# Gathering x1 rows of 64 values in place of keys and values, in a fused spectral convolution and sampled attention

## The chip, the cores and the metric

One core of one Trainium2 chip runs the whole program in one launch. The metric is the time of the program on the device in microseconds; of a kernel the median of several runs is given. One further execution was recorded by the hardware profiler.

## The reference

The input x is (8, 64, 256, 256): batch, channels, rows, columns. All data are float32. Two layers are computed, one behind the other:

```python
x = x + _L0_conv_ref(_gn(x), w1, w2)                                # layer 0: spectral convolution
x = x + _L1_conv_ref(_gn(x), Wq, bq, Wk, bk, Wv, bv, Wo, bo)        # layer 1: sampled attention

Q, K, V = conv1x1(x, Wq, bq), conv1x1(x, Wk, bk), conv1x1(x, Wv, bv)   # layer 1, x normalised
off = conv1x1(Q, Wo, bo)                                            # 4 pairs of offsets per pixel
rx = clip(gx + off[:, :, 0], 0, W - 1).astype(int)                  # 4 positions per pixel
ry = clip(gy + off[:, :, 1], 0, H - 1).astype(int)
Kg, Vg = K and V at (ry, rx)
attn = sigmoid(einsum('bchw,bcrhw->brhw', Q, Kg) / 8)
out = einsum('brhw,bcrhw->bchw', attn, Vg)
```

`_gn` normalises groups of two channels over the whole image. Layer 0 takes a two-dimensional cosine transform, keeps 64 x 32 modes, mixes the channels in each mode and transforms back. The result of layer 0 with its residual is called x1. For each pixel, layer 1 fetches the keys and values of four pixels whose place is known only from the data.

## The kernel before

The program walks through the eight images of the batch (below: batches). Layer 0 of batch 0 is done first, alone; then, while layer 1 of a batch runs, layer 0 of the next one is done beside it. Batch 7 has no work beside it.

Layer 1 works on groups of 512 pixels, 128 groups a batch and 1024 in all. Pixel number p x 4 + j of a group sits on partition p. There is a table in device memory with one row per pixel, 64 keys and 64 values (512 B); two such tables alternate. For each group:

- PE, `front` (L642): four products give 64 query values and 8 offsets per pixel (`ps_qo<-wqo,xg`).
- DVE, `front` (L860): eight small steps turn offsets into positions; the last one (L883) writes `idx`.
- POOL, `gather` (L506, L514): 16 indirect DMAs, each of 128 rows, one row per partition, into one of five buffers of `rows`. In every eighth group POOL does 14; the other two columns are fetched row by row by SP and ACT (`take_rows`, L355, L371), spread over the seven groups before.
- ACT, `attend` (L1117): copies the query to `ps_a` (the copy `ps_a<-qs`), later the sigmoid (L1124).
- DVE, `attend` (L911): product with the keys (L921), sum over channels (L925), product with the values (L927), sum over the four samples (L930, `ysum`).
- PE, `finish` (L662, L669): four transposes of `ysum` to `ps_y`; DVE, `finish` (L933, L936): adds `ps_y` to x1; SP stores it.

The engines take the work in slots, one per group, written out eight at a time (`slots`, L121; one turn is eight slots, u = 0 to 7). In slot G, PE does `front` of group G + 1, `finish` of G - 2 and a piece of layer 0 for the next batch; DVE does `front` of G + 1, its share of the piece (`prepare`), `finish` of G - 2 and `attend` of G - 1; ACT in the same order, with three quarters of its row loads inside `prepare` and the last one between the query copy and the sigmoid. All engines only wait for semaphores; nothing reorders the work at run time.

A batch has four quarters of 32 slots, by the piece of layer 0 in them: A (`slot_a`) the row transform, B (`slot_b`) the column transform and the mixing of channels (L552, L575, L565), C (`slot_c`) the way back to planes and x1, D (`slot_d`) the products of keys and values for the next table: `kv` on PE (L613, L620), `keep_kv` on DVE (L804) and on ACT (L1086), which stores 1 MB per slot for four groups. SP loads the x1 groups for it (`load_groups`, L403), each when PE has finished the slot two before. Behind quarters A and C stand a sum of statistics (`statistic`) and small products; behind C `normalised_weights` (L638) folds the normalisation into the weights of key, value, query and offset, and ACT copies them to `wkv` and `wqo` (L1099). In batch 0 the same four pieces run in front of all groups.

POOL and the row loads of SP and ACT begin a batch when its table is complete (`table_complete`, L349). A gather also waits for its positions (`idx_ready`) and for its buffer (`pv_done`).

Of the kernel before, what the change touches and what calls it, by code (L numbers as in the profile page):

```python
# [40 lines left out]
P = 128  # L41
# [3 lines left out]
R = 4  # L45
# [11 lines left out]
KV = 2 * C  # L57
QO = C + 2 * R
# [122 lines left out]
def spectral_conv_and_sampled_attention(nc, x, w1, w2, Wq, bq, Wk, bk, Wv, bv, Wo, bo, consts, out):  # L181
    ctx = ExitStack()
    with ctx:
# [11 lines left out]
        tab = [nc.dram_tensor(f"kv_rows{i}", (H * W, KV), F32, kind="Internal").ap() for i in range(2)]  # L195
# [19 lines left out]
        waug = sb("waug", [C + 1, KV + QO])  # L215
        norm = sb("norm", [C + 1, C + 1])
        wkv = sb("wkv", [C + 1, KV])
# [3 lines left out]
        qs = sb("qs", [P, RR, J * C])  # L221
# [5 lines left out]
        rows = sb("rows", [P, RR + 1, NG, KV])  # L227
# [7 lines left out]
        prod = sb("prod", [P, NG, C])  # L235
        pv = prod
        ysum = sb("ysum", [P, J, C])
# [12 lines left out]
        kvs = sb("kvs", [P, 2, 4, J * KV])  # L250
        Us = kvs[:, 0, 0:2, 0:W]
# [26 lines left out]
        q = ps_a[:, 0:J * C]  # L278
        attn = ps_a[:, J * C:J * C + NG]
# [22 lines left out]
        q_staged = sem("q_staged")  # L302
        pv_done = sem("pv_done")
# [26 lines left out]
        kv_ready = sem("kv_ready")  # L330
        kv_copied = sem("kv_copied")
        kv_stored = sems("kv_stored", 2)
# [16 lines left out]
        def table_complete(eng, b):  # L349
            stored = value(eng, 16 * (SEG // 2) * (b + 1))  # L350
            lead(eng)
            for k in range(2):
                eng.wait_ge(kv_stored[k], stored)

        def take_rows(eng, engine, which, landed, G, u, par, piece=0, pieces=1):  # L355
# [13 lines left out]
            for k, pixel in enumerate(picked):  # L369
                p = a + k  # L370
                eng.dma_start(rows[p:p + 1, RR, HELPED + which, :], tab[par][bass.ds(pixel, 1), :]).then_inc(landed, 16)  # L371
# [5 lines left out]
        def _(sp):  # L377
# [25 lines left out]
            def load_groups(n, s, u):  # L403

                at_least(sp, kv_ready, GROUPS * n + 4 * s - 4)
# [99 lines left out]
        def _(pool):  # L505
            def gather(G, u, par):  # L506
# [21 lines left out]
        def _(pe):  # L528
# [4 lines left out]
            def rowdct(n, s, u):  # L533
                k = SEG * n + s
                at_least(pe, t1_written, k - 1)
                at_least(pe, kv_copied, GROUPS * n)
# [76 lines left out]
            def kv(n, s, u):  # L613
                pe.wait_ge(xd_loaded[u % 2], 16 * (SEG // 2 * n + uses(s, u, 2)))
                for i in range(4):

                    at_least(pe, kv_copied, GROUPS * n + 4 * s + i - 1)
                    px = xd[:, u % 2, i, :].rearrange("c (p j) -> c j p", j=J)
                    for j in range(J):
                        last = mm_(ps_b[i % 2][:, KV * j:KV * (j + 1)], px[:, j, :], wkv[:, :], start=True, stop=True)  # L620
                    last.then_inc(kv_ready, 1)
# [597 lines left out]
```

## Time and profile before

| | before |
|---|---|
| median of 3 runs | 20927.14 us |
| lowest and highest run | 20927.01 and 20927.93 us |
| profiled execution | 20946.57 us |
| its span, first to last instruction | 20944.8 us |
| POOL busy | 15247.6 us, 73% |
| DVE busy | 10195.7 us, 49% |
| PE busy (products) | 8751.8 us, 42% |
| ACT busy | 1647.7 us, 8% |

A share is that of the span. Instructions that only issue a DMA or read a register are not counted as busy, so ACT and SP, which issue many single-row loads, are occupied for longer than the table says. TensorE's granted clock is at full speed in the first slice of the page and at half in the others. DMA engines moved 117 GB/s in the mean.

### The profile page before, as it was taken

Reading aid. Unit: us, or ns where it says so; the run is one execution under the profiler, and the core shown is the slowest. Engines: PE = TensorE matmul, PEld = TensorE weight load, DVE = VectorE, ACT = ScalarE, POOL = GpSimd, SP = SyncE. Lnnn points to the kernel's source line nnn. Section 1 sums busy time; section 2 is a strip of 40 time slices with the busy share of each in tenths; the row PEclk is TensorE's granted clock in tenths of the full one; section 3 lists DMA queues with packets and bytes.
Section 4 is the critical chain, followed back from the end, with each engine's and each line's share of the span. In section 5 each row is a group of like instructions: output and inputs, shape, how many; then the busy total and the mean of one; then the engine's idle time right before and its main releaser. Section 6 shows DMA issues by size and latency. Waiting matters only on the chain.

```text
span 20944.8 us, 290552 instructions
## 1 busy us (share of the span) xinstructions
PE 8751.8 (42%) x46598; PEld 7966.8 (38%) x46598; DVE 10195.7 (49%) x17651; ACT 1647.7 (8%) x5619; POOL 15247.6 (73%) x16132
## 2 busy tenths in 40 slices
PE   8635353453534435354443534435343453521111
PEld 8634243442534334343343524435243342511111
DVE  2444554445544455445554455544555445544444
ACT  1000000000000000000000000000000000000000
POOL 0477777777777777777777777777777777777777
PEclk9555555555555555555555555555555555555555
DMA  8446454554536545374443745446454564532222
GB/s 165 148 102 121 121 147 111 110 117 125 149 100 114 121 129 143 97 118 119 136 135 97 121 120 139 125 101 119 124 144 114 109 119 121 149 80 67 69 68 65
DMA packets 2191706, 2450.47 MB, mean 117 GB/s; under 512 B 1399312, under 2 KB 1432080, under 8 KB 2189968
## 3 DMA queue, kind: packets, MB, share of 16 engines
q1 hardware_dynamic: 1469072, 965.58, 22.3%
q0 software_dynamic: 516096, 1058.00, 20.8%
q10 hardware_dynamic: 204800, 411.14, 5.5%
q14 instruction: 1553, 12.72, 0.2%
q8 instruction: 185, 3.03, 0.1%
HBM read 1896.45 MB, written 536.87 MB: 116 GB/s over the span
## 4 chain that ended last, share of the span: by engine, by line
POOL 72%; issue 23%; PE 3%; POOLq 1%; DVE 0%; DMA 0%; ACTq 0%; ACT 0%; SPq 0%; DVEq 0%
POOL rows L514 72%; PE ps_b L620 1%; PE ps_b L565 1%; PE ps_b L543 1%; POOLq L171 0%; PE ps_b L603 0%; POOLq L178 0%; PE ps_b L552 0%; PE ps_b L593 0%; ACTq L371 0%; DMA rows<-kv_rows,idx 0%; ACTq L366 0%; ACT T1s L999 0%; POOLq L128 0%; DMA x<-x1o 0%
## 5 line engine op out<-in xcount | busy, mean ns | idle before, releaser
L514 POOL DMA_INDIRECT rows<-kv_rows,idx x16128 | 15247.4, 945 | 5684.3 <-issue 4916.6
L669 PE MATMUL ps_y<-cst,ysum 128*64 128x128 f32 x4096 | 1058.6, 414 | 11608.5 <-DVE ysum L930 6601.6
L669 PEld LDWEIGHTS ps_y<-cst,ysum 128*64 128x64 f32 x4096 | 551.7, 158 | 11863.8 <-issue 11788.1
L921 DVE TENSOR_TENSOR prod<-rows,ps_a 128x1024 f32<-128x1024 f32 x1024 | 1249.8, 1221 | 7097.7 <-DMA rows<-kv_rows,idx 5676.2
L648 PE MATMUL ps_qo<-wqo,xg 65*128 65x72 f32 x8192 | 2119.3, 439 | 12.6 <-ACT wqo L999 7.4
L648 PEld LDWEIGHTS ps_qo<-wqo,xg 65*128 65x128 f32 x8192 | 2002.5, 329 | 170.6 <-issue 159.8
L620 PE MATMUL ps_b<-wkv,xd 65*128 65x128 f32 x8192 | 1953.5, 440 | 0.6 <-DMA xd<-x 0.6
L930 DVE TENSOR_REDUCE ysum<-prod 128x256 f32<-128x1024 f32 x1024 | 1930.0, 1885 | 35.0
L620 PEld LDWEIGHTS ps_b<-wkv,xd 65*128 65x128 f32 x8192 | 1934.3, 329 | 8.9 <-DMA xd<-x 0.6
L565 PE MATMUL ps_b<-xds,wm 128*64 128x2 f32 x16384 | 1843.2, 249 | 0.4
L565 PEld LDWEIGHTS ps_b<-xds,wm 128*64 128x64 f32 x16384 | 1822.4, 203 | 50.1 <-issue 50.1
L927 DVE TENSOR_TENSOR prod<-rows,ps_a 128x1024 f32<-128x1024 f32 x1024 | 1250.7, 1221 | 795.2 <-ACT ps_a L1124 791.4
L808 DVE COPY kvs<-ps_b 128x512 f32<-128x512 f32 x1024 | 707.9, 691 | 1206.5 <-PE ps_b L620 1184.6
L925 DVE TENSOR_REDUCE score<-prod 128x16 f32<-128x1024 f32 x1024 | 1248.9, 1220 | 35.0
L936 DVE TENSOR_TENSOR xg<-ps_y,xg 64x512 f32<-64x512 f32 x1024 | 1083.2, 1058 | 60.8 <-DVE bn L767 48.3
L543 PEld LDWEIGHTS ps_b<-cst,xa 128*128 128x128 f32 x4096 | 900.9, 333 | 38.7 <-issue 18.3
L543 PE MATMUL ps_b<-cst,xa 128*128 128x64 f32 x4096 | 897.7, 415 | 27.6 <-DMA xa<-in_x 27.6
L999 ACT ACTIVATE ps_a<-qs 128x256 f32<-128x256 f32 x1024 | 410.4, 401 | 3259.3 <-issue 2546.0
L999 ACT ACTIVATE qs<-ps_qo 128x256 f32<-128x256 f32 x1024 | 390.2, 381 | 3330.9 <-DVE pos L869 2610.6
L794 DVE TENSOR_TENSOR x1o<-ps_b,xa 128x512 f32<-128x512 f32 x512 | 329.5, 685 | 580.0 <-PE ps_b L603 578.4
L1124 ACT ACTIVATE ps_a<-score 128x16 f32<-128x16 f32 x1024 | 191.8, 187 | 5306.0 <-DVE score L925 4304.2
L603 PE MATMUL ps_b<-kvs,cst 64*128 64x256 f32 x2048 | 538.0, 645 | 64.9 <-ACT kvs L999 62.8
(90 smaller groups left out, 5023.0 us busy)
## 6 DMA issues: line engine op xcount, KB each, us to landing
xa<-in_x SPq DMA_DIRECT2D x512, 512.0 KB
wm<-in_L_conv_weights SPq DMA_DIRECT2D x256, 1024.0 KB
kv_rows<-kvs ACTq DMA_DIRECT2D x256, 1024.0 KB
rows<-kv_rows SPq DMA_DIRECT2D x16384, 0.5 KB
rows<-kv_rows ACTq DMA_DIRECT2D x16384, 0.5 KB
rows<-kv_rows,idx POOLq DMA_INDIRECT x16128
x<-x1o ACTq DMA_DIRECT2D x256, 512.0 KB
xg<-x SPq DMA_DIRECT2D x1024, 128.0 KB, 3.0
```

The costliest lines, as they stand in the source:

```text
L514: nc.gpsimd.indirect_dma_start(out=rows[:, v, k, :], out_offset=None, in_=tab[par], in_offset=bass.IndirectOffsetOnAxis(ap=idx[:, u % RR, ...
L543: last = mm_(T[:, v, i, :], xa[:, u % RP, i, a:a + P], Dr[:, j, :], start=(j == 0), stop=(j == 1))
L565: last = mm_(ps_b[1][0:C, 2 * kw:2 * kw + 2], wm[:, u // 2 % 2, :, MODES * (u % 2) + kw], xds[:, u % 2, kw, :], start=True, stop=True)
L620: last = mm_(ps_b[i % 2][:, KV * j:KV * (j + 1)], px[:, j, :], wkv[:, :], start=True, stop=True)
L648: last = mm_(ps_qo[u % 2][:, QO * j:QO * (j + 1)], px[:, j, :], wqo[:, par, :], start=True, stop=True)
L669: last = nc.tensor.transpose(ps_y[0:C, P * j:P * (j + 1)], ysum[:, j, :], ident)
L921: v_.tensor_tensor(prod[:, :, :].rearrange("p (j r) c -> p j r c", j=J), rows[:, v, :, 0:C].rearrange("p (j r) c -> p j r c", j=J), q_px, ...
L925: v_.tensor_reduce(score[:, :], prod[:, :, :], axis=AX.X, op=ALU.add).then_inc(score_ready, 1)
L927: v_.tensor_tensor(pv[:, :, :], rows[:, v, :, C:KV], attn.unsqueeze(2).broadcast_to([P, NG, C]), op=ALU.mult).then_inc(pv_done, 1)
L930: v_.tensor_reduce(ysum[:, :, :], pv[:, :, :].rearrange("p (j r) c -> p j c r", j=J), axis=AX.X, op=ALU.add)\
L936: v_.tensor_tensor(x1_px, ps_y[0:C, :].rearrange("c (j p) -> c j p", j=J), x1_px, op=ALU.add)\
L999: return nc.scalar.activation(o, i, ACT.Copy)
```

## The change

The table holds x1 itself, one row of 64 values (256 B) per pixel, not keys and values. Keys and values are linear in x1, so the rest follows by algebra:

- The key weights go into the query product. `normalised_weights` makes the product of the normalised query weights and key weights once per batch (`qkT`), and `wqo` then gives 65 query values per pixel (64 for the channels of x1, one for the constant) and 8 offsets. `CA` is 65, `QO` 73.
- The gathered rows get a 65th column that is set to 1 once at the start, so all of DVE's attention works on 65 columns.
- The weighted sum is one of x1 rows. PE transposes it (`turn_sums`), ACT copies it to `yT` (`keep_sums`), PE multiplies it with the value weights in one product of 512 columns (`project`), and DVE adds it. This takes one slot more: in slot G, `project` and `finish` are those of G - 3.
- `kv` becomes `turn_rows`: 16 transposes a slot bring four x1 groups to rows; two copies on DVE and one store of 0.5 MB follow.

```diff
-KV = 2 * C
-QO = C + 2 * R
+CA = C + 1
+QO = CA + 2 * R
...
-        tab = [nc.dram_tensor(f"kv_rows{i}", (H * W, KV), F32, kind="Internal").ap() for i in range(2)]
+        tab = [nc.dram_tensor(f"x1_rows{i}", (H * W, C), F32, kind="Internal").ap() for i in range(2)]
...
-        rows = sb("rows", [P, RR + 1, NG, KV])
+        rows = sb("rows", [P, RR + 1, NG, CA])
...
                     nc.gpsimd.indirect_dma_start(
-                        out=rows[:, v, k, :], out_offset=None, in_=tab[par],
+                        out=rows[:, v, k, 0:C], out_offset=None, in_=tab[par],
                         in_offset=bass.IndirectOffsetOnAxis(ap=idx[:, u % RR, k:k + 1], axis=0),
...
+            def turn_rows(n, s, u):
+                loaded = value(pe, 16 * (SEG // 2 * n + uses(s, u, 2)))
+                lead(pe)
+                pe.wait_ge(xd_loaded[u % 2], loaded)
+                for half in range(2):
...
+                    at_least(pe, rows_copied, copied)
+                    for i in range(2):
+                        px = xd[0:C, u % 2, 2 * half + i, :].rearrange("c (p j) -> c j p", j=J)
+                        for j in range(J):
+                            at = C * (J * i + j)
+                            last = nc.tensor.transpose(ps_b[half][:, at:at + C], px[:, j, :], ident[0:C, 0:C])
+                    last.then_inc(rows_ready, 1)
...
-                mm_(ps_m[0:C + 1, PM_W:PM_W + KV + QO], norm[:, :], waug[:, :], start=True, stop=True).then_inc(wn_ready, 1)
+                mm_(ps_m[0:CA, PM_W:PM_QT], norm[:, :], waug[:, C:3 * C + 2 * R], start=True, stop=True)
+                mm_(ps_m[0:C, PM_QT:PM_QT + CA], waug[:, 2 * C:3 * C], norm[:, :], start=True, stop=True)
+                mm_(ps_m[0:C, PM_QT + CA:PM_QK], waug[:, 0:C], norm[:, :], start=True, stop=True).then_inc(wn_ready, 1)
...
+                pe.wait_ge(qk_ready, ready)
+                mm_(ps_m[0:CA, PM_QK:PM_QK + CA], qkT[:, 0:CA], qkT[:, CA:2 * CA], start=True, stop=True)\
+                    .then_inc(qk_done, 1)
...
-            def finish(G, u):
+            def turn_sums(G):
...
                 pe.wait_ge(y_summed, summed)
                 at_least(pe, out_ready, written)
                 for j in range(J):
-                    last = nc.tensor.transpose(ps_y[0:C, P * j:P * (j + 1)], ysum[:, j, :], ident)
-                last.then_inc(y_ready, 1)
+                    last = nc.tensor.transpose(ps_y[0:CA, P * j:P * (j + 1)], ysum[:, j, :], ident)
+                last.then_inc(y_turned, 1)
+
+            def project(G, wpar):
+                kept = value(pe, G + 1)
+                lead(pe)
+                pe.wait_ge(y_kept, kept)
+                mm_(ps_y[0:C, :], wv[:, wpar, :], yT[:, :], start=True, stop=True).then_inc(y_ready, 1)
...
+                    if not isinstance(G, int) or G >= 3:
+                        project(G - 3, vpar)
                     if not isinstance(G, int) or G >= 2:
-                        finish(G - 2, (u - 2) % TURN)
+                        turn_sums(G - 2)
...
+                    if not isinstance(G, int) or G >= 3:
+                        finish(G - 3, (u - 3) % TURN)
                     if prepare:
                         prepare()
-                    if not isinstance(G, int) or G >= 2:
-                        finish(G - 2, (u - 2) % TURN)
...
+            def keep_sums(G):
+                act.wait_ge(y_turned, G + 1)
+                at_least(act, y_ready, G)
+                copy(yT[:, :], ps_y[0:CA, :]).then_inc(y_kept, 1)
...
+                    if not isinstance(G, int) or G >= 2:
+                        keep_sums(G - 2)
                     if not isinstance(G, int) or G >= 1:
                         attend(G - 1, (u - 1) % TURN, rows_piece)
...
+            finish(B * GROUPS - 3, TURN - 3)
+            attend(B * GROUPS - 1, TURN - 1)
             finish(B * GROUPS - 2, TURN - 2)
-            attend(B * GROUPS - 1, TURN - 1)
             finish(B * GROUPS - 1, TURN - 1)
```

How the order of instructions changes is shown at three places. In the rows below, a line number is that of the kernel in question, `xN` counts equal instructions, and `waits` names the semaphores an instruction waits for.

First PE in front of all groups, from the normalised weights of batch 0 to the first slots of its table. Before:

```order
L640 MATMUL ps_m<-waug,norm 65x200 [waits norm_ready]
L648 MATMUL ps_qo<-wqo,xg 128x72 [waits xg_loaded0,wkvqo_ready]
L648 MATMUL ps_qo<-wqo,xg 128x72 x3
L653 MATMUL ps_qo<-wqo,xe 128x8 [waits xe_loaded,consts_loaded]
L620 MATMUL ps_b<-wkv,xd 128x128 [waits xd_loaded0]
L620 MATMUL ps_b<-wkv,xd 128x128 x7
L620 MATMUL ps_b<-wkv,xd 128x128 [waits kv_copied]
```

With the change:

```order
L653 MATMUL ps_m<-waug,norm 65x136 [waits norm_ready]
L654 MATMUL ps_m<-norm,waug 64x65
L655 MATMUL ps_m<-norm,waug 64x65
L659 MATMUL ps_m<-qkT 65x65 [waits qk_ready,consts_loaded]
L668 MATMUL ps_qo<-wqo,xg 128x73 [waits xg_loaded0,wkvqo_ready]
L668 MATMUL ps_qo<-wqo,xg 128x73 x3
L673 MATMUL ps_qo<-wqo,xe 128x8 [waits xe_loaded,consts_loaded]
L633 MATMUL ps_b<-cst,xd 128x64 [waits consts_loaded,xd_loaded0]
L633 MATMUL ps_b<-cst,xd 128x64 x7
L633 MATMUL ps_b<-cst,xd 128x64 [waits consts_loaded]
```

One product of weights became four, the last of them behind a wait for ACT's copy, and the products of x1 with key and value weights became transposes of x1 with half the columns.

Second PE in a slot of quarter B (transforms L552 and L560, transposes L575 and L583, mixing L565 and L573). Before:

```order
L648 MATMUL ps_qo<-wqo,xg 128x72 [waits xg_loaded7,q_copied]
L648 MATMUL ps_qo<-wqo,xg 128x72 x3
L669 MATMUL ps_y<-cst,ysum 64x128 [waits out_ready,y_summed,consts_loaded]
L669 MATMUL ps_y<-cst,ysum 64x128 x3
L552 MATMUL ps_b<-cst,T1s 64x32 [waits xds_ready,t1_staged]
L552 MATMUL ps_b<-cst,T1s 64x32 x3
L575 MATMUL ps_b<-cst,ofs 32x64 [waits v_written,ofs_ready,consts_loaded]
```

With the change:

```order
L668 MATMUL ps_qo<-wqo,xg 128x73 [waits xg_loaded4,q_copied]
L668 MATMUL ps_qo<-wqo,xg 128x73 x3
L696 MATMUL ps_y<-yT,wv 64x512 [waits y_kept,consts_loaded]
L689 MATMUL ps_y<-cst,ysum 65x128 [waits out_ready,y_summed,consts_loaded]
L689 MATMUL ps_y<-cst,ysum 65x128 x3
L560 MATMUL ps_b<-cst,T1s 64x32 [waits xds_ready,t1_staged]
L560 MATMUL ps_b<-cst,T1s 64x32 x3
L583 MATMUL ps_b<-cst,ofs 32x64 [waits v_written,ofs_ready,consts_loaded]
```

The projection of the group three before stands between the query product and the transposes. The transposes wait, as before, for `out_ready`, which DVE's addition of the group before sets.

Third DVE in a slot of quarter B, from the positions to the first product of the attention. Before:

```order
L883 SCALAR_TENSOR_TENSOR idx<-posr 128x16 [waits pos_step]
L784 TENSOR_SCALAR xds<-ps_b,rstd 64x32 [waits mixed,coldct_done]
L784 TENSOR_SCALAR xds<-ps_b,rstd 64x32
L936 TENSOR_TENSOR xg<-ps_y,xg 64x4x128 [waits y_ready]
L915 ISA
```

With the change:

```order
L917 SCALAR_TENSOR_TENSOR idx<-posr 128x16 [waits pos_step]
L972 TENSOR_TENSOR xg<-ps_y,xg 64x4x128 [waits y_ready]
L817 TENSOR_SCALAR xds<-ps_b,rstd 64x32 [waits mixed,coldct_done]
L817 TENSOR_SCALAR xds<-ps_b,rstd 64x32
L949 ISA
```

The addition to x1 (L936, now L972) moved ahead of the work for the next batch. Since PE's transposes of the same slot wait for it, it now stands ahead of PE's work for the next batch as well.

## Rows read from the trace of the kernel before

**Rows 1.** The chain that ended last: shares of the span by engine.

```profile
POOL 72%; issue 23%; PE 3%; POOLq 1%; DVE 0%; DMA 0%; ACTq 0%; ACT 0%; SPq 0%; DVEq 0%
```

**Rows 2.** Waits of POOL: who waited for whom, us in total, times, longest us.

```profile
POOL rows L514 <- issue: 4916.6, 16122, 0.3
POOL rows L514 <- DMA kv_rows<-kvs: 766.4, 2, 766.1
```

**Rows 3.** Stretches: length, busy time of each engine (instructions), PE clock, DMA share, GB/s.

```profile
521.00:640.00 119.00, 118.88 (x509) 118.88 (x510) 45.64 (x77) 0.38 (x1) 0.00 (x0) 0.50 0.65 199
...
1400.00:2000.00 600.00, 342.01 (x2611) 311.96 (x2609) 267.75 (x493) 57.91 (x219) 453.62 (x481) 0.50 0.73 121
...
18450.00:20900.00 2450.00, 354.85 (x1525) 316.66 (x1525) 1005.12 (x1735) 119.63 (x389) 1852.29 (x1961) 0.50 0.26 68
```

**Rows 4.** The chain in order of time, first table: start us, us, what.

```profile
515.35 5.73 DMA xd<-x
521.12 239.32 PE ps_b L620 x1024
761.32 4.30 DMA kv_rows<-kvs
766.61 1.08 POOL rows L514
```

**Rows 5.** Groups by line, shapes apart: count, busy us, mean ns, idle before.

```profile
L514 POOL DMA_INDIRECT rows<-kv_rows,idx x16128 | 15247.4, 945 | 5684.3 <-issue 4916.6 <-DMA kv_rows<-kvs 766.4 <-DVE idx L883 1.2
...
L620 PE MATMUL ps_b<-wkv,xd 65*128 65x128 f32 x8192 | 1953.5, 440 | 0.6 <-DMA xd<-x 0.6
...
L669 PE MATMUL ps_y<-cst,ysum 128*64 128x128 f32 x4096 | 1058.6, 414 | 11608.5 <-DVE ysum L930 6601.6 <-issue 5006.8
```

**Rows 6.** Timeline: positions and first gather of a group, quarter D, then quarter B.

```profile
7703.46 0.17 DVE L883 SCALAR_TENSOR_TENSOR idx<-posr 128x16 uint32<-128x16 f32 x1
...
7717.56 0.95 POOL L514 DMA_INDIRECT rows<-kv_rows,idx  x1 [0.31 <-issue]
...
8964.66 0.17 DVE L883 SCALAR_TENSOR_TENSOR idx<-posr 128x16 uint32<-128x16 f32 x1
...
8978.02 0.94 POOL L514 DMA_INDIRECT rows<-kv_rows,idx  x1 [0.30 <-issue]
```

**Rows 7.** Timeline of a slot in quarter B, from the start of the slot before.

```profile
16690.88 0.16 DVE L867 TENSOR_TENSOR pos<-ps_qo,cst 128x16 f32<-128x16 f32 x1
...
16707.20 0.16 DVE L867 TENSOR_TENSOR pos<-ps_qo,cst 128x16 f32<-128x16 f32 x1
...
16707.38 1.03 PE L669 MATMUL ps_y<-cst,ysum 128*64 128x128 f32 x4 [5.00 <-issue]
...
16708.65 0.17 DVE L883 SCALAR_TENSOR_TENSOR idx<-posr 128x16 uint32<-128x16 f32 x1
...
16709.63 7.20 PE L565 MATMUL ps_b<-xds,wm 128*64 128x2 f32 x64
...
16710.09 1.08 DVE L936 TENSOR_TENSOR xg<-ps_y,xg 64x512 f32<-64x512 f32 x1
...
16718.22 0.37 ACT L999 ACTIVATE ps_a<-qs 128x256 f32<-128x256 f32 x1
```

**Rows 8.** Timeline in quarter D: starts of two slots a turn apart.

```profile
17958.16 0.16 DVE L867 TENSOR_TENSOR pos<-ps_qo,cst 128x16 f32<-128x16 f32 x1
...
18116.35 0.16 DVE L867 TENSOR_TENSOR pos<-ps_qo,cst 128x16 f32<-128x16 f32 x1
```

**Rows 9.** Timeline at the end of the program.

```profile
20937.86 1.88 DVE L930 TENSOR_REDUCE ysum<-prod 128x256 f32<-128x1024 f32 x1
...
20940.92 1.05 DVE L936 TENSOR_TENSOR xg<-ps_y,xg 64x512 f32<-64x512 f32 x1 [1.17 <-PE ps_y L669]
```

**Rows 10.** DMA queues: packets, MB, share of 16 engines (q0 the gathers, q1 SP's queue).

```profile
q1 hardware_dynamic: 1469072, 965.58, 22.3%
q0 software_dynamic: 516096, 1058.00, 20.8%
```

More of the change, by code:

```diff
@@ L370, in take_rows @@
                 p = a + k
-                eng.dma_start(rows[p:p + 1, RR, HELPED + which, :], tab[par][bass.ds(pixel, 1), :]).then_inc(landed, 16)
+                eng.dma_start(rows[p:p + 1, RR, HELPED + which, 0:C], tab[par][bass.ds(pixel, 1), :]).then_inc(landed, 16)
         block = ctx.enter_context(nc.Block())
@@ L611, in stage_c @@
                     planes(n, s - 1, (u - 1) % TURN)
[L613 to L621, printed above, removed]
+            def turn_rows(n, s, u):
[3 more added lines that the diff above has]
+                for half in range(2):
+                    copied = value(pe, 2 * (SEG * n + s) + half - 1)
+                    lead(pe)
[6 more added lines that the diff above has]
+                    last.then_inc(rows_ready, 1)
             def statistic(f):
@@ L691, in _ @@
             normalised_weights(0)
-            pe.wait_ge(wkvqo_ready, 2)
+            pe.wait_ge(wkvqo_ready, 3)
             front(0, 0, 0)
-            slots(pe, lambda s, u: kv(0, s, u), first=True)
+            slots(pe, lambda s, u: turn_rows(0, s, u), first=True)
             def batch(b, par):
@@ L726, in slot_d @@
                     main(G0 + 3 * SEG + s, u, 1 - par if isinstance(s, int) and s == SEG - 1 else par)
-                    kv(n, s, u)
-                slots(pe, slot_a, first=first)
+                    turn_rows(n, s, u)
+                slots(pe, slot_a, first=True)
                 statistic(2 * n)
@@ L743, in _ @@
             batches(pe, batch)
-            finish(B * GROUPS - 2, TURN - 2)
-            finish(B * GROUPS - 1, TURN - 1)
+            project(B * GROUPS - 3, (B - 1) % 2)
+            turn_sums(B * GROUPS - 2)
+            project(B * GROUPS - 2, (B - 1) % 2)
+            turn_sums(B * GROUPS - 1)
+            project(B * GROUPS - 1, (B - 1) % 2)
         @block.vector
@@ L754, in _ @@
             v_.memset(xe[C:C + 1, :], 1.0).then_inc(memsets_done, 1)
+            v_.memset(rows[:, :, :, C:CA], 1.0).then_inc(memsets_done, 1)
             v_.memset(norm[C:C + 1, 0:C], 0.0).then_inc(memsets_done, 1)
@@ L947, in _ @@
             front(0, 0, 0)
-            slots(dve, lambda s, u: keep_kv(0, s, u), first=True)
+            slots(dve, lambda s, u: keep_rows(0, s, u), first=True)
             def batch(b, par):
@@ L1143, in _ @@
             front(0, 0)
-            slots(act, lambda s, u: keep_kv(0, s, u, 0), first=True)
+            slots(act, lambda s, u: keep_rows(0, s, u, 0), first=True)
             def batch(b, par):
```

108 lines of the change are left out of this document (64 added, 44 removed).

## The prediction, made blind

> **What bounds the kernel now.** I read the chain of waits first. POOL's gathers hold 72% of it, and 23% is "issue", time in which POOL waited for nothing the profile shows [rows 1]. The list of waits says the same from POOL's side: of its idle time 4916.6 us lies in 16122 gaps of 0.3 us at most, and 766.4 us is one wait, for the first table [rows 2]. Once it has begun, POOL never stops. The view by stretches shows that its pace does not follow the load: 481 gathers in 600 us while the DMA engines were 73% busy, 1961 in 2450 us while they were 26% busy, 1.25 us each both times [rows 3]. So the span is a start of 766.6 us, 16128 gathers of 1.25 us (0.945 busy and 0.30 between two [rows 5]), which is 20,163 us, and an end of some 14 us. PE (42%), DVE (49%) and ACT matter in the start, in the end, and where they make POOL wait.
>
> How near they are to that is the second reading. Eight groups hold 7 x 16 + 14 = 126 gathers, so a turn of eight slots may take 126 x 1.25 = **157.5 us** on the other engines. Their lead is the time from the write of a group's positions (L883) to the first gather of that group. It is smallest behind the two sums of statistics: 8978.02 - 8964.83 = 13.2 us at the start of quarter B and 7717.56 - 7703.63 = 13.9 us at the start of quarter D [rows 6]. No position is ever late by more than that gap (1.2 us in all behind L883 [rows 5]).
>
> **The change, part by part.**
>
> *Gathers.* Their number, their 128 indices each and their place stay; only the row goes from 512 to 256 B. The trace holds no gather of another row size. It bounds the matter from both sides: if the busy part followed the bytes, a gather would take 0.30 + 0.47 = 0.77 us; if nothing does, 1.25. The pace that ignores a DMA share of 26 or 73% [rows 3] speaks for work per index, so I take 1.25 and a change of **0**.
>
> Behind the gathers, each 256 B row costs a DMA engine something between half a 512 B row and one of q1's packets, which are mostly below 512 B. A 512 B row is 20.8% of 16 x 20944.8 us over 16128 x 128 rows, 33.8 ns; a q1 packet is 22.3% of the same over 1469072, 50.9 ns [rows 10]. The gathers' 20.8% thus become 10 to 31%, and the busiest quarter's 73% [rows 3] becomes 63 to 83%: not full. The Trainium skill (DMA: Bandwidth & Descriptors, section Specifications) speaks against the smaller row: below 512 B the engine reads, modifies and writes. By that rule the upper end, 83%, is the likelier; neither end changes POOL's pace, and the late landing that it could bring is in a rival below.
>
> *The first table.* PE works without a gap from 521.12 to 760.44 us on the products of keys and values, 1024 records of 0.234 us, and the first gather follows its last store at 766.61 [rows 4]. An f32 product leaves two records (8192 for 4096 products), a transpose one (4096 for 4 a group) [rows 5]. The change puts 512 transposes of the same x1 tiles there. At 0.234 each PE needs 120 us, or 3.74 us for each of the 32 slots (7.48 now); at the interval of the transposes of the sums, (1.03 - 0.41) / 3 = 0.205 us [rows 5, 7], 105 us. Then DMA is next: a slot now moves 0.5 MB in and 1 MB out at 65% of the engines [rows 3], 4.86 us of their full time. Half of the outgoing bytes go but none of the pieces (512 a slot, 1 KB for 2 KB), so it needs 3.24 us if bytes count and 4.86 if pieces do. And a load is asked for only when PE has left the slot two before; the first took 5.73 us to land [rows 4], among other loads, which gives (5.73 + 3.74) / 2 = 4.7 us. Between 3.3 and 4.9 I take 4.4, nearer to the upper end because PE, load and store now all lie at about 4: 141 us. **Gain 98 us**, ends 134 and 82. The skill (TensorE: Matmul & The Clock Gate, section Terms) calls the transpose mode four times faster for FP32; by it PE would need 60 us, the DMA's 3.24 us a slot would decide, and the gain would be 135; rows 5 show half the records, not a quarter.
>
> *Ahead of it* stand three weight products for one, two more small ACT copies and the product of query and key weights. Each is a fraction of a microsecond, and some of it lies under the load of 5.73 us: **+2 us** (0 to 4).
>
> *Each group after that.* ACT gets one more copy (sums, 65x512) between the work of the next batch and the copy of the query. The copy of 256 columns took 0.37 us [rows 7]; doubled in width I put 0.5 us on ACT's chain. PE gets one product of 512 columns, some 1.3 us, in the pause before the next slot. What weighs more is order: DVE now does the residual addition (`finish`, 1.08 us) right behind the positions, and PE's transposes of the sums wait for it, so that all of PE's work for the next batch starts later. In quarter B now: slot start 16707.20, transposes at 16707.38, mixing 16709.63 to 16716.83, query copied by 16718.59, next slot 16.3 us after the last [rows 7]. With the change: positions by 1.6 us, addition to 2.8, transposes from 2.9, mixing 2.2 later at 5.1 to 12.3, kept result, sums and query by 13.1; then 6.4 us of DVE and sigmoid as now. A slot takes 19.6 us where it took 16.3; the one without row loads by ACT 0.5 less, the one with the early positions some 2 more: 19.1 + 6 x 19.6 + 21.6 = **158.3 us a turn, against 157.5**. B loses its slack, but at under 1 us a turn, 3 us over its four turns, of a lead of 13 and more.
>
> Quarters A and C have ACT's loads of single rows as their longest chain and get 0.5 us a slot, 4 us a turn; both refill their lead today, so this stays inside the budget. Quarter D is at the limit already: 18116.35 - 17958.16 = 158.2 us for a turn [rows 8]. There 32 records of products become 16 transposes (3.7 us less), which pays for the later start, and the store behind which ACT's next row loads queue shrinks to half: I expect -8 to +3 us a turn. **0** for all of this, because the lead covers it: the cover is 13 us a batch, and without it each microsecond over 157.5 in a turn costs 4 us a quarter, 28 us over seven batches.
>
> *The end.* Behind the last sum (20937.86) now come transposes and addition, done at 20941.97 [rows 9]. The change adds the copy, the projection and the addition of the group before, which moved behind the last attention: 0.6 + 1.3 + 1.05, with three more hand-overs **+3.5 us** (1.5 to 6).
>
> **Sum:** -98 + 0 + 2 + 0 + 3.5 = -92.5 us. The profiled execution took 20946.6 us (span 20944.8), 19.4 above the median of the runs, 20927.1; I move the same sum to the median: **20835 us**.
>
> **The rivals.** *The slots outgrow the gathers (slower).* Place: PE's stall behind `finish` in quarter B, then ACT's extra copy in C. If a turn of B and of C is 5 to 6 us over 157.5, each quarter takes 20 to 24 us of lead, 45 together, against 13 to 24 that are there, and POOL waits some 25 us in each of seven batches: +175, with the gain 21,010 us. It decides from about 160.5 us a turn in B. For it: B lands at 158.3 by my own sum, and rows that land late would push it. Against: mixing, 7.2 us, is unmoved, and D gets shorter. The skill's rule on rows below 512 B (section Specifications, above) is one that would make rows land late; no run here shows it yet.
>
> *The same, in part:* only the statistics or the wait for the next table run dry, 5 to 10 us a batch: 20,870 to 20,905.
>
> *The gather gets cheaper with its bytes.* At 0.77 us POOL stops being the bound, and the slots take over: 158 us in B and D, some 146 in A and C. Half of 18,000 us would shrink by 7%, to about 20,200. For it: nothing in the trace has another row size. Against: the pace that ignores load.
>
> *The first table does not get faster:* loads and stores wait on each other at 7 us a slot, and only some 15 us are won: 20,915. Against: the engines have 35% free there [rows 3].
>
> **How the numbers follow.** Forecast 0.70, slower slots 0.07, the partial case 0.12, the cheaper gather 0.05, the table without gain 0.06. About 0.2%, 42 us, is what a measurement of this kernel can tell from no change. Faster by more: 0.70 + 0.05 and two thirds of the partial case, 0.83; within: the rest of it and the table, 0.10; slower 0.07. The range takes the bounds of the first table (20,799 to 20,851) and the partial case up to 20,892; 0.18 stays outside: 20,797 to 20,892.
>
> **What the profile after would show.** The first gather near 670 us, with 512 records of transposes in about 140 us before it; gathers of 0.945 us with gaps of 0.30; no wait of POOL for positions or for a table beyond a few microseconds; slots of B that no longer wait for gathered rows; an end 3 to 4 us longer. A gather of another length, or waits of POOL for DVE's positions that add up to more than 40 us, would make the prediction wrong.

## The result, and the profile after

| | before | after |
|---|---|---|
| median of 5 runs each | 20927.93 us | 20818.64 us |
| lowest and highest run | 20927.01 and 20929.02 us | 20811.10 and 20819.41 us |
| profiled execution, and its span | 20946.57 and 20944.8 us | 20811.10 and 20809.2 us |
| POOL busy | 15247.6 us | 15221.6 us |
| DVE, PE, ACT busy | 10195.7, 8751.8, 1647.7 us | 9906.8, 9452.2, 2134.6 us |

The change made the kernel faster by 109.3 us: the ratio is 0.9947, with a 95% interval of 0.9933 to 0.9962. The forecast was 20835 us, 92.5 below.

Cut at POOL's first and last gather, the profiled executions compare like this. The start ends at 654.02 us instead of 766.61, 112.6 sooner. The end, from the start of the last gather to the last instruction, takes 17.4 us instead of 13.6. The stream of 16128 gathers between takes 20137.8 us instead of 20164.6, but that is no gain of the change: the profiled execution of before lies 18.6 us above its own median, and a difference of pace of this size is found between executions of one kernel (last section). Start and end alone give -108.8, within 0.5 us of the difference of the medians, -109.3.

The chain of waits of after, shares of the span by engine, and POOL's waits (us in total, times, longest us); they answer to [rows 1] and [rows 2]:

```profile
POOL 70%; issue 23%; PE 2%; ACTq 2%; DVE 1%; POOLq 1%; DMA 1%; ACT 0%; DVEq 0%; SPq 0%
...
POOL rows L522 <- issue: 4917.3, 16127, 0.3
POOL rows L522 <- DVE idx L917: 653.6, 1, 653.6
```

Nothing has replaced POOL: 16127 gaps of 0.3 us at most, and one wait, that for the start. The list names the positions of group 1 (L917) for it, because they were written last before the first gather; POOL stood before `table_complete`, whose last store had been issued some 3.5 us earlier.

The stretches, as in [rows 3] (length, busy time of each engine, PE clock, DMA share, GB/s):

```profile
521.00:640.00 119.00, 64.41 (x478) 59.80 (x477) 42.51 (x74) 0.39 (x1) 0.00 (x0) 0.50 0.94 251
1400.00:2000.00 600.00, 388.93 (x2478) 311.12 (x2477) 274.54 (x494) 71.57 (x247) 453.49 (x481) 0.50 0.57 92
18450.00:20770.00 2320.00, 568.01 (x1678) 351.52 (x1678) 966.82 (x1638) 172.03 (x485) 1753.45 (x1859) 0.50 0.19 41
```

In the start PE was busy for 118.9 of 119 us and is now busy for 64; the DMA engines went from 65 to 94%. In the stretch of 600 us POOL makes 481 gathers in both kernels, and the DMA share fell from 73 to 57%.

Two slots of the first table in the chain in order of time (start us, us, what), and its end; this answers to [rows 4]:

```profile
525.96 2.16 PE ps_b L633 x16
528.14 5.62 DMA xd<-x
533.85 2.16 PE ps_b L633 x16
536.03 5.71 DMA xd<-x
...
647.06 2.15 PE ps_b L633 x16
...
654.02 1.07 POOL rows L522
```

Sixteen transposes take 2.16 us, and a load takes the time to the next. Load and PE alternate over two buffers, two slots in 7.9 us in the lines shown and in 8.1 us in the mean up to the last.

Groups of after, as in [rows 5]:

```profile
L522 POOL DMA_INDIRECT rows<-x_rows,idx x16128 | 15221.4, 944 | 5570.9 <-issue 4917.3
...
L696 PE MATMUL ps_y<-yT,wv 65*64 65x512 f32 x2048 | 1991.3, 1076 | 2518.3 <-ACT yT L1036 2517.4
...
L1036 ACT ACTIVATE yT<-ps_y 65x512 f32<-65x512 f32 x1024 | 608.6, 594 | 3295.5 <-issue 3076.4
```

A slot of quarter B in the timeline, to the start of the next; it answers to [rows 7]:

```profile
16598.84 0.17 DVE L901 TENSOR_TENSOR pos<-ps_qo,cst 128x16 f32<-128x16 f32 x1
...
16600.45 0.17 DVE L917 SCALAR_TENSOR_TENSOR idx<-posr 128x16 uint32<-128x16 f32 x1
...
16600.55 1.05 DVE L972 TENSOR_TENSOR xg<-ps_y,xg 64x512 f32<-64x512 f32 x1
...
16601.74 1.09 PE L689 MATMUL ps_y<-cst,ysum 128*65 128x128 f32 x4 [6.45 <-DVE xg L972]
...
16603.66 7.21 PE L573 MATMUL ps_b<-xds,wm 128*64 128x2 f32 x64
...
16611.05 0.59 ACT L1036 ACTIVATE yT<-ps_y 65x512 f32<-65x512 f32 x1
...
16611.54 0.38 ACT L1036 ACTIVATE ps_a<-qs 128x260 f32<-128x260 f32 x1
...
16618.09 0.17 DVE L901 TENSOR_TENSOR pos<-ps_qo,cst 128x16 f32<-128x16 f32 x1
```

The leads behind the two sums, by the same groups as in [rows 6]: the positions of the group after the sum of statistics and the first gather of that group, in D and then in B.

```profile
7584.30 0.18 DVE L917 SCALAR_TENSOR_TENSOR idx<-posr 128x16 uint32<-128x16 f32 x1
...
7597.42 0.94 POOL L522 DMA_INDIRECT rows<-x_rows,idx  x1 [0.30 <-issue]
...
8839.22 0.17 DVE L917 SCALAR_TENSOR_TENSOR idx<-posr 128x16 uint32<-128x16 f32 x1
...
8856.08 0.94 POOL L522 DMA_INDIRECT rows<-x_rows,idx  x1 [0.30 <-issue]
```

They are 12.9 and 16.7 us. For before, [rows 6] show the gather ahead of the right one in both places: counted from the start, with 126 gathers in eight groups, the first gathers of these groups are the next ones,

```profile
7718.81 0.95 POOL L514 DMA_INDIRECT rows<-kv_rows,idx  x1 [0.30 <-issue]
...
8979.27 0.94 POOL L514 DMA_INDIRECT rows<-kv_rows,idx  x1 [0.30 <-issue]
```

so the leads before were 15.2 us in D and 14.4 us in B, one gather more than the 13.9 and 13.2 of the prediction. D starts with 2.2 us less lead than before, B with 2.3 us more.

A turn of D takes 151.0 us:

```profile
7582.54 0.17 DVE L901 TENSOR_TENSOR pos<-ps_qo,cst 128x16 f32<-128x16 f32 x1 [5.67 <-PE ps_qo L679]
...
7733.51 0.16 DVE L901 TENSOR_TENSOR pos<-ps_qo,cst 128x16 f32<-128x16 f32 x1
```

The same turn of the same batch took 157.1 us before; the 158.2 of [rows 8] are a later turn of another batch.

The end, as in [rows 9], with the projection and addition that the change put there, and the gathers' queue, as in [rows 10]:

```profile
20798.46 1.93 DVE L966 TENSOR_REDUCE ysum<-prod 128x260 f32<-128x1040 f32 x1
...
20802.62 0.59 ACT L1036 ACTIVATE yT<-ps_y 65x512 f32<-65x512 f32 x1 [5.02 <-PE ps_y L689]
...
20803.35 1.94 PE L696 MATMUL ps_y<-yT,wv 65*64 65x512 f32 x2 [0.78 <-ACT yT L1036]
20805.33 1.04 DVE L972 TENSOR_TENSOR xg<-ps_y,xg 64x512 f32<-64x512 f32 x1 [3.98 <-PE ps_y L696]
```
```profile
q0 software_dynamic: 516096, 529.51, 13.9%
```

### The profile page after: what moved, and what is told of

It reads as the page before. It is cut to its first block, busy times and chain, and to the rows that moved or that the text cites. A ratio compares the mean times of both kernels' runs of the same rounds, so it can differ in the third digit from the quotient of the medians.

```text
span 20809.2 us, 291951 instructions
## 1 busy us (share of the span) xinstructions
PE 9452.2 (45%) x44598; PEld 7034.6 (34%) x44598; DVE 9906.8 (48%) x17140; ACT 2134.6 (10%) x6659; POOL 15221.6 (73%) x16132
## 3 DMA queue, kind: packets, MB, share of 16 engines
q0 software_dynamic: 516096, 529.51, 13.9%
## 4 chain that ended last, share of the span: by engine, by line
POOL 70%; issue 23%; PE 2%; ACTq 2%; DVE 1%; POOLq 1%; DMA 1%; ACT 0%; DVEq 0%; SPq 0%
POOL rows L522 70%; PE ps_b L573 1%; ACTq L374 1%; ACTq L379 1%; PE ps_b L551 1%; DMA xd<-x 0%; POOLq L171 0%; DVE prod L962 0%; DVE prod L956 0%; DVE score L960 0%; POOLq L178 0%; PE ps_b L611 0%; PE ps_b L633 0%; DVE x1o L827 0%; DMA rows<-x_rows,idx 0%
## 5 line engine op out<-in xcount | busy, mean ns | idle before, releaser
L522 POOL DMA_INDIRECT rows<-x_rows,idx x16128 | 15221.4, 944 | 5570.9 <-issue 4917.3
L689 PE MATMUL ps_y<-cst,ysum 128*65 128x128 f32 x4096 | 1113.3, 426 | 8410.9 <-DVE xg L972 8392.4
L956 DVE TENSOR_TENSOR prod<-rows,ps_a 128x1040 f32<-128x1040 f32 x1024 | 1267.2, 1237 | 7501.2 <-DMA rows<-x_rows,idx 4417.7
L689 PEld LDWEIGHTS ps_y<-cst,ysum 128*65 128x65 f32 x4096 | 736.1, 220 | 10096.5 <-issue 10096.5
L696 PE MATMUL ps_y<-yT,wv 65*64 65x512 f32 x2048 | 1991.3, 1076 | 2518.3 <-ACT yT L1036 2517.4
L668 PE MATMUL ps_qo<-wqo,xg 65*128 65x73 f32 x8192 | 2156.7, 444 | 9.9 <-ACT wqo L1036 6.3
L966 DVE TENSOR_REDUCE ysum<-prod 128x260 f32<-128x1040 f32 x1024 | 1974.0, 1928 | 106.0 <-DVE prod L962 0.5
L573 PE MATMUL ps_b<-xds,wm 128*64 128x2 f32 x16384 | 1844.1, 249 | 0.3
L573 PEld LDWEIGHTS ps_b<-xds,wm 128*64 128x64 f32 x16384 | 1823.2, 203 | 49.7 <-issue 49.7
L962 DVE TENSOR_TENSOR prod<-rows,ps_a 128x1040 f32<-128x1040 f32 x1024 | 1267.1, 1237 | 400.9 <-ACT ps_a L1169 400.9
L960 DVE TENSOR_REDUCE score<-prod 128x16 f32<-128x1040 f32 x1024 | 1265.5, 1236 | 35.3
L972 DVE TENSOR_TENSOR xg<-ps_y,xg 64x512 f32<-64x512 f32 x1024 | 1069.4, 1044 | 8.2 <-PE ps_y L696 6.4
L1036 ACT ACTIVATE yT<-ps_y 65x512 f32<-65x512 f32 x1024 | 608.6, 594 | 3295.5 <-issue 3076.4
L633 PE MATMUL ps_b<-cst,xd 64*128 64x64 f32 x4096 | 557.0, 326 | 58.2 <-DMA xd<-x 56.5
```

The lines of the kernel that those rows point to most:

```text
L522: nc.gpsimd.indirect_dma_start(out=rows[:, v, k, 0:C], out_offset=None, in_=tab[par], in_offset=bass.IndirectOffsetOnAxis(ap=idx[:, u % RR ...
L573: last = mm_(ps_b[1][0:C, 2 * kw:2 * kw + 2], wm[:, u // 2 % 2, :, MODES * (u % 2) + kw], xds[:, u % 2, kw, :], start=True, stop=True)
L668: last = mm_(ps_qo[u % 2][:, QO * j:QO * (j + 1)], px[:, j, :], wqo[:, par, :], start=True, stop=True)
L689: last = nc.tensor.transpose(ps_y[0:CA, P * j:P * (j + 1)], ysum[:, j, :], ident)
L696: mm_(ps_y[0:C, :], wv[:, wpar, :], yT[:, :], start=True, stop=True).then_inc(y_ready, 1)
L956: v_.tensor_tensor(prod[:, :, :].rearrange("p (j r) c -> p j r c", j=J), rows[:, v, :, :].rearrange("p (j r) c -> p j r c", j=J), q_px, op ...
```

## The experiments

All start from the changed kernel. Each set ran on one chip with the kernel before beside it, whose median was 20960.6 us in the first set, 20919.4 in the second, 20919.9 in the third and 20925.3 in the fourth. So times are compared with the kernel before of the same set.

**Set 1: wide gathers.** Does the 256 B row matter to POOL? `pairs` is the same table seen as rows of two pixels.

```diff
-  out=rows[:, v, k, 0:C], out_offset=None, in_=tab[par],
+  out=rows[:, v, k, 0:2 * C], out_offset=None, in_=pairs[par],
-  out=idx[:, u % RR, :], in0=posr[:, 1, :], scalar=float(W), in1=posr[:, 0, :],
+  out=idx[:, u % RR, :], in0=posr[:, 1, :], scalar=float(W // 2 - 1), in1=posr[:, 0, :],
```

> The changed kernel, but POOL's gathers fetch 512 bytes an index again, out of the same table of 64-value rows (a pair of neighbouring rows, numbered 127y + x, so that the pair is another than the sampled pixel's; the output leaves out the right sampling). Theory (a gather's time goes by its 128 indices, not by its bytes): 0.944 us busy and 0.30 between two, first gather at about 654 us, DMA share of the quarters up by 5 to 10 points; 20,805 to 20,832 us, no difference from the changed kernel (20,818.6). Rival (the smaller row shortened the stream; in the two profiled executions it is 26.8 us shorter): 20,840 to 20,850 us, gathers at 945.4 ns and above. A second rival (wide rows land late, slots of quarter B outgrow the gathers): POOL waits for positions, some 20 us more.

Measured: 20852.7 us, 107.9 below before (the changed kernel in its own set: 109.3 below). The profiled execution took 20813.7 us: gathers of 944 ns, one wait of 655.4 us for the start, no wait for positions behind it.

```profile
L523 POOL DMA_INDIRECT rows<-x_rows,idx x16128 | 15221.8, 944 | 5573.0 <-issue 4917.6 <-DVE idx L918 655.4
```

The queue's share is 20.0%, against 12.9 to 13.9 in the executions with 256 B. The stream, from the first gather to the last, takes 20138.8 us here and 20137.8 with 256 B. So the bytes make no difference to POOL, and the shorter stream of the profiled execution of after is not theirs. The absolute median lies above both ranges expected, but the kernel before was 33 us slower in this set too; by the difference to it the rival's 27 us are not there.

**Set 1: four load buffers.** What holds a slot of the first table at 4.05 us? The buffer is u % 4 then, with four semaphores.

```diff
-  xd = sb("xd", [C + 1, 2, 4, GP])
+  xd = sb("xd", [C + 1, 4, 4, GP])
-  at_least(sp, rows_ready, 2 * (SEG * n + s) - 2)
+  at_least(sp, rows_ready, 2 * (SEG * n + s) - 6)
```

> The changed kernel with four x1 load buffers for the table stage in place of two. In the start a slot now takes 4.05 us: a load of 5.5 us and PE's 2.2 us share two buffers, (5.5 + 2.2 + 0.3) / 2 = 4.0. Theory (the start waits for the latency of loads): a load can be asked for while two others are under way, the slot falls to what the DMA engines need, 0.92 x 4.05 = 3.73 us, and the 32 slots give 10 us (6 to 14): first gather at 640 to 648 us, 20,805 to 20,812 us. Rival (the DMA engines are the bound already, the 8% idle is loss between transfers): first gather at 652 to 656, 20,818 us; loads take 10 us each instead of 5.5. Second rival (loads that run ahead hold up the stores): later than 656.

Measured: 20837.0 us, 123.6 below before; first gather after a wait of 641.2 us (653.6). In the fourth set, beside the changed kernel:

> The changed kernel as it is, as the companion of the next run on one chip: 107 to 112 us below the kernel before.

> Four load buffers, once more, now beside the changed kernel on one chip (the first time it stood beside it only by way of the kernel before: 123.5 us below that one, and its first gather came 12.4 us sooner). Theory (the store of the rows holds the start now, the DMA engines being full, and the earlier start comes through whole): 11 to 15 us below the run of the changed kernel beside it, first gather at 640 to 642. Rival (the 14 us were scatter between sets): within 4 us of it.

Measured: the changed kernel 20817.2 us (ratio 0.9948, interval 0.9932 to 0.9965), four buffers 20804.0 us (0.9942, interval 0.9925 to 0.9958), 13.3 below it; its first gather came after a wait of 635.9 us (652.1), earlier than expected. Stretch of its start, and what DVE waited for in the first run of it:

```profile
521.00:640.00 119.00, 69.97 (x515) 64.72 (x513) 44.58 (x84) 0.92 (x3) 2.97 (x3) 0.50 0.99 279
```
```profile
562.79 1.29 DVE L841 COPY xrows<-ps_b 128x512 f32<-128x512 f32 x2 [3.38 <-DMA x_rows<-xrows]
```

With two buffers the latency of the load held the start; with four the engines are full (0.99) and DVE waits for the stores of the rows, which have two buffers. Whether the full engines or these two buffers hold the start now was not separated. All four executions lie below all four of the changed kernel (20800.8 to 20804.1 against 20816.5 to 20818.8 us), and in the first set four buffers stood 123.6 us below before, where the changed kernel stands at 109.3; the two intervals against before overlap all the same.

**Set 1: the transposes three times.** Does what the start gives come through to the end? The edit is in `turn_rows`, for the start alone.

```diff
-  for i in range(2):
+  for i in list(range(2)) * 3:
```

> The changed kernel with each transpose of the first table done three times over (same output). Theory (all of the gain is the earlier first gather, and it comes through to the end one for one): PE needs 3 x 2.15 = 6.45 us a slot, the slot becomes PE's, 6.5 to 6.8 us instead of 4.05, the first gather moves by 32 x 2.6 = 83 us to about 737 (730 to 745), and the time to 20,900 (20,893 to 20,912). Rival (the gain is in the gathers or elsewhere, the start is covered): 20,815 to 20,835 with the same late first gather made up later.

Measured: 20912.0 us (ratio 0.9977, interval 0.9967 to 0.9986), 48.6 below before instead of 109.3. First gather at 713.6 us, 59.6 later than in the changed kernel, and the time 60.7 more. One for one, as expected; the size I missed: PE works through 1536 transposes without a gap,

```profile
521.88 46.27 PE ps_b L633 x384
...
615.16 93.65 PE ps_b L633 x768
```

and then one takes 0.122 us, not the 0.134 of 2.15 / 16: a slot of 5.86 us, not 6.5.

**Set 3: the transposes as products.** What made PE's part of the slot so short? The edit is again for the start alone.

```diff
-  nc.tensor.transpose(out, px[:, j, :], ident[0:C, 0:C])
+  mm_(out, px[:, j, :], ident[0:C, 0:C], start=True, stop=True)
```

> The changed kernel with each transpose of the first table written as a plain f32 product with the identity (same tile, same 64 moving columns, same output; the tables of the later batches keep the transposes). A transpose takes 0.122 us here when PE works without a gap, one of the products of the kernel before took 0.468 (two records of 0.234, 128 moving columns). Theory (a record costs by its moving columns, and a product has two records where a transpose has one): 2 x 0.122 = 0.244 us a tile, 3.9 us a slot, which with a load of 5.5 us over two buffers makes (5.5 + 3.9) / 2 = 4.7 to 4.9 us instead of 4.05: first gather 20 to 30 us later, at 674 to 684, and 85 us below the kernel before. Rival (four to one, the transpose mode's factor): 0.49 us a tile, 7.8 us a slot, PE without a gap, first gather at about 770 to 775, where it was before the change, and the time of the kernel before. Second rival (the operand's load sets the record, not its columns): 2 x 0.234, 7.5 us a slot, first gather at 762 to 768.

Measured: 20923.7 us, against 20919.9 for the kernel before (ratio 1.0002, interval 0.9992 to 1.0012). The chain:

```profile
522.06 239.16 PE ps_b L634 x1024
766.02 1.08 POOL rows L522
```

This is the start of before to the microsecond [rows 4], with 64 moving columns where before had 128: 0.234 us a record, two records a product. The time is where the second rival put it. That the columns do not set a record here is shown; that the load of the operand does, as this rival has it, is not. And with the start back at 766 us the whole gain is gone. The 3.8 us above before agree with the longer end, but lie inside the interval. So there is no gain without the transposes of the first table, and what else the change does moves the time by no more than some microseconds in sum.

One part of the change stays untested beside them: the table's stores are half as large. By [rows 3] a slot with 1 MB of stores kept the DMA engines busy for 4.86 us, more than the 4.05 us that a slot takes now, so the transposes alone might have gained less.

**Sets 1 and 2: longer slots in B.** How much does the lead cover? ACT gets copies into a spare tile in each slot of B, two, then four.

```diff
   keep_sums(G - 2)
+  for r in range(2):
+      copy(spare[:, r, :], ones[0:CA, 0:1].broadcast_to([CA, 512])).then_inc(spared, 1)
   attend(G - 1, (u - 1) % TURN, rows_piece)
```

> The changed kernel with two more ACT copies of 65x512 (about 0.6 us each) in every slot of quarter B, between the copy of the sums and that of the query: 1.2 us a slot on the chain that sets the slot. A turn of B that takes 158.4 us now would take 168. Theory (a lead of 16 to 26 us in B covers the excess until it is used up): lead after the four turns 17, 7, 0, 0 with POOL waits of about 16 us in B and 4 behind the statistics, 20 us a batch, 140 us in seven batches (90 to 190): 20,910 to 21,010 us, the waits named for the position writes of B's third and fourth turns. Rival (no cover: each microsecond in a slot is paid, 1.2 x 32 x 7): +270, 21,088. Rival (the slots wait for gathered rows anyway): nothing, 20,818.

Measured: 20880.4 us, 80.2 below before, so 29 above the changed kernel and not 140. A slot grew by 0.95 us, a turn from 158.4 to 164.2. In batch 2 (counted from 0) the lead is 14.3 us at the start of B, 16.4 after one turn, 10.3 after two, 3.3 after three. It is used up at the end of the quarter, and POOL waits twice, for the last positions of B and for those behind the sum of statistics, 5.9 us over the usual 0.30:

```profile
6967.98 0.95 POOL L524 DMA_INDIRECT rows<-x_rows,idx  x1 [1.87 <-issue]
6992.30 0.95 POOL L524 DMA_INDIRECT rows<-x_rows,idx  x1 [4.61 <-issue]
```

> Four ACT copies of 65x512 more in every slot of quarter B, where the run with two had slots 0.95 us longer (19.25 to 20.2), a turn of 164.8 us, a lead that fell by 6.5 us a turn from 19 to 0, and 29 us more in all. Theory (the lead is a store: what a turn takes over 157.5 is free until it is used up, and full price after): slots of 21.1 us, a turn of 172.3; the lead of 11 to 12 after the first slot falls to 6 in the first turn, is gone in the second, then 14 us of waits a turn, and 4 at the start of C: 38 to 44 us a batch, about 290 us in seven (240 to 320), 21,060 to 21,140 us at the pace of the changed kernel's runs, 180 to 320 above the changed kernel in this set in any case. Rival (cost in proportion to the copies, no store of lead): twice the 29 us of the run with two, 58 us.

Measured: 21064.0 us, 254.4 above the changed kernel of the same set. Slots of 21.2 us, a turn of 172.0; the lead is gone in the second turn, and from there each group waits, and the start of C too:

```profile
6745.63 0.94 POOL L524 DMA_INDIRECT rows<-x_rows,idx  x1 [1.64 <-issue]
6766.94 0.94 POOL L524 DMA_INDIRECT rows<-x_rows,idx  x1 [1.64 <-issue]
```

The store of lead is real, and so is the full price behind it: 7.8 us more a turn from the one run to the other cost 225 us, 29 per microsecond (28 would be 4 turns in 7 batches). Note that the waits are put down to "issue"; only their length tells them from the usual gap.

**Set 2: half the indices.** What does a gather's time depend on?

```diff
-  out=rows[:, v, k, 0:C], out_offset=None, in_=tab[par],
-  in_offset=bass.IndirectOffsetOnAxis(ap=idx[:, u % RR, k:k + 1], axis=0),
+  out=rows[0:P // 2, v, k, 0:C], out_offset=None, in_=tab[par],
+  in_offset=bass.IndirectOffsetOnAxis(ap=idx[0:P // 2, u % RR, k:k + 1], axis=0),
```

> Each of POOL's gathers fetches rows for 64 of the 128 pixels (the other half of the gathered rows is left out, the products run on constants there); as many instructions and semaphores as before. Theory (a gather's busy time is work per index): 0.47 us busy and 0.30 between two, 0.77 a gather; POOL then needs 97 us a turn and waits for positions, the slots set the time: turns of 158 us in B, 154 in C, 150 in D, some 146 in A, the last batch, which prepares nothing, at 100 to 125: 19,300 to 19,900 us. Rival (a fixed cost of the instruction, whatever it fetches): 0.945 us as now, 20,815 to 20,860. In between, 0.7 us busy: POOL needs 126 us a turn, and the slots set B, C and D all the same: 19,400 to 20,000; the mean busy time in the profile tells which.

Measured: 20242.5 us, 567 below the changed kernel of the set. The gathers:

```profile
L522 POOL DMA_INDIRECT rows<-x_rows,idx x16128 | 14560.5, 903 | 5667.4 <-issue 5005.9
```

Half the indices save 41 of 944 ns. If the time is linear in the indices, which two points cannot show, that is an estimate of 0.64 ns an index and some 0.86 us that come with the instruction. My theory of work per index falls, the rival of a fixed cost is right up to those 41 ns. The queue's packets are as many as before (516096, 32 a gather), so this run cannot tell a cost of the instruction from one of its packets. POOL's busy time fell by 661 us and its idle time rose by 97. A turn of gathers is now 126 x 1.203 = 151.6 us. The turns of B take 154 to 157 us and those of C 152 to 156, and they use the lead up. POOL then waits at two places in a batch, in D for the first positions behind the sum of statistics (up to 12 us) and at the start of the next batch (up to 6 us); in B itself it does not wait.

**Set 2: the changed kernel again.**

> The changed kernel as it is, beside the kernel before and the two experiments of this set on one chip. On the chip of the first set the kernel before took 20,960.6 us and two experiments with the stream of the changed kernel had single executions 38 to 42 us apart (20,813 and 20,853). Theory (executions differ by 0.2% in the pace of the gathers, the difference to before does not): 105 to 112 us below the kernel before of this set. Rival (the gain of 109 us came from the pace of one chip): under 95 or over 125.

Measured: 20809.6 us, 109.8 below before (ratio 0.9947, interval 0.9931 to 0.9964). The difference to before is the same here as on the first chip, within 1 us; the absolute times are 9 us apart.

## Why the prediction was right, and where not

| term | forecast, us | measured, us |
|---|---|---|
| first table | -98 (-134 to -82) | -113.9 (start -112.6, less the weights) |
| weights chain | +2 | +1.3 |
| gathers | 0 | 0 (wide gathers) |
| each group after that | 0 | 0 (no wait of POOL) |
| end | +3.5 | +3.8 |
| sum | -92.5 | -108.8 by the profiles, -109.3 by the medians |

**The mechanism was right.** POOL's pace did not change, so the start and the end made the difference, and the transposes written as products, which undo the earlier start alone, undid the whole gain. A start made 59.6 us longer made the time 60.7 us longer.

**The mis-sized step is PE's share of the first table.** I put 0.234 us on a transpose (3.74 us a slot) and set aside a gain of 135 because [rows 5] show half the records of a product, not a quarter. That counted records and not their length. A product takes two records of 0.234 us, a transpose one of 0.122: 0.468 to 0.122, 3.8 to one, all of it at a granted clock of 0.50, the lower level (1.2 GHz).

The Trainium skill (TensorE: Matmul & The Clock Gate, section Terms) calls the transpose mode four times faster for FP32. The runs here agree, with 3.8. The 60 us of PE that I had worked out by it are 62 (512 x 0.122) without gaps and 69 in the slots as they run.

The form of the slot was right: load and PE take turns over two buffers. With the true PE time, (5.6 + 2.2 + 0.4) / 2 = 4.1 us, against 4.7 in the prediction; I had taken 4.4. The 4.4 was a judgement between two ends, and partly luck: by the 4.7 that the form gave with the PE time of the prediction, the gain would have been 89. The load is why the gain stopped short of 135. The DMA term lies between my ends of 3.24 and 4.86: 94% of 4.05, 3.8 us a slot. With four load buffers the first gather comes 16 us sooner, with the DMA engines full.

**The end** came out at 3.8 for 3.5, with parts of other sizes: the projection takes 1.94 us (in the lines of the end above), not the 1.3 of the prediction, and the hand-overs take less than was set aside for them.

**Gathers: right number, wrong reason.** From a pace that ignores the load I argued for work per index. Half the indices saved 4%. What the trace allowed was only that the load of the DMA engines doesn't count; it could not tell an index from an instruction. The rival of a gather that gets cheaper with its bytes is gone: 256 and 512 B take 944 ns alike.

**Small rows.** A 256 B row costs a DMA engine 13.9% of 16 x 20809.2 us over 2064384 rows, 22.4 ns (33.8 for 512 B): the gathers' 20.8% became 13.9, inside my 10 to 31 and near its lower end. Other executions give 12.9% for 256 B and 20.0% for 512 B, so 21 ns and 32. The Trainium skill (DMA: Bandwidth & Descriptors, section Specifications) has rows below 512 B read, modified and written; here a row got cheaper by a third and the stretch I called busiest fell from 73 to 57%, so no run shows a price for that, and POOL had no wait that would point to late rows.

**The slots of B** came out as worked out: 158.3 us a turn in the prediction, 158.4 in batch 5 (21.0, 19.4, 19.3, 19.2, 19.8, 19.3, 19.1 and 21.3 us). That is near the upper end: in all seven batches a turn of B that has no sum of statistics in it takes 155.9 to 159.1 us, 157.6 in the mean, where POOL's own turn is 157.3. Mixing was to begin at 5.1 us into the slot and begins at 4.8, the query was to be copied by 13.1 and is by 13.1. The lead falls by less than 1 us a turn there, in batch 5 from 23.3 by way of 22.9 to 22.1. As the prediction said, the slots of B hardly wait for gathered rows any more; these are DVE's waits for them in quarter B of batch 5, before and after (us in total, times, longest us):

```profile
DVE prod L921 <- DMA rows<-kv_rows,idx: 192.7, 16, 14.0
...
DVE prod L956 <- DMA rows<-x_rows,idx: 11.5, 1, 11.5
```

The first turns of D got 6 us shorter, toward the near end of -8 to +3. PE's part of a slot fell there from 7.7 to 2.2 us, since 16 transposes take the place of 16 products with two records each; that this is the cause was not tested by a run. The lead rises again within two turns, to 28 us.

**The rival of slots that outgrow the gathers** had the right place and price and lacked 6 us a turn. Its deciding point I set at 160.5 us; two copies put B at 164.2 and cost 29 us, where 6.7 us over 157.5 should have cost 188 without cover. So the cover is some 23 us a batch and not the 13 I gave. That 13 was one gather short by its reading (14.4), and it was the lead at its lowest: the short first slots of B give back part of what the sum of statistics takes (14.3 to 22.0 us from one group to the next in batch 2 of that run).

## What to carry to other kernels

Where one engine runs without a stop, only what lies ahead of it, behind it, or holds it up counts: cut the span at its first and last instruction before costing an edit. Size a stage by its alternation (load and compute over n buffers), and recompute it with each new compute time, since the next bound (here the load's latency, then the stores with the DMA engines full) is close behind. What covers a longer slot is a store of lead: a longer slot is free until the lead is used up, and then costs in full.

## What the runs showed that was not expected

- An indirect gather's time hardly depends on its size: 0.903 us with 64 indices, 0.944 with 128, the same with 256 and 512 B an index, with 0.30 us to the next.
- An f32 product's record took 0.234 us with 64 and with 128 moving columns, while a transpose of the same tile took 0.122.
- The pace of the gathers differs between executions of one kernel by up to 0.2%: wide gathers took 20813.7 us once, in the profiled execution, and 20852.1 to 20855.4 in three others of the same set, and four load buffers and the transposes three times show the same, 38 and 41 us apart. The traces place the difference in the gather itself, with 0.305 us to the next throughout. Wide gathers took 15221.8 us of POOL's time in the profiled execution, 943.8 ns each. The profiled execution of two more copies in B, in the same set, has the longer pace, 946.2 ns each, 38 us more for the same number:

```profile
L524 POOL DMA_INDIRECT rows<-x_rows,idx x16128 | 15259.7, 946 | 5605.4 <-issue 4946.5 <-DVE idx L919 655.9 <-DVE prod L964 3.0
```

The profiled execution of before, with 15247.4 us [rows 5], lies between. What sets the pace stays open. It moves absolute times by 40 us; the medians of the changed kernel and of wide gathers lay between 107.9 and 109.8 us below the kernel before of their set all the same.
